# Ten lots of routing instead of six in the last turn of a mixture-of-experts and attention kernel, with its first weighted step at step 5

### Which function is being tuned?

```python
x = x + 0.5 * ffn(layernorm(x))
x = x + attention(layernorm(x))
x = x + 0.5 * ffn(layernorm(x))

# ffn: 32 experts of width 64 in 4 groups, and one shared expert of width 128
scores = sigmoid(x @ gate_w.T); choice = scores + bias
masked = choice where the group is one of the best 2 (sum of its top 2), else 0
idx = top8(masked); w = 2.5 * scores[idx] / (sum(scores[idx]) + 1e-20)
y = sum over the 8 of w * (silu(x @ gate_e.T) * (x @ up_e.T)) @ down_e.T
y = y + (silu(x @ sg.T) * (x @ su.T)) @ sd.T
```

### What was edited?

The routing of turn 3 starts as before with routing steps 0 to 2 at step 10 of turn 2. The other 23 were given out at steps 12, 13, 15 and 16 of turn 2 and step 0 of turn 3; they are now given out over steps 12 to 16 of turn 2 and steps 0 to 3 of turn 3. The first weighted step of turn 3 was step 3 and is now step 5; steps 5 and 6 weigh two pairs each, and no down product stands in steps 5 and 6. TensorE's transposes of the weights and ScalarE's copy of them move from step 1 to step 4, and the masking on GpSimd from step 14 to step 16 of turn 2.

```diff
-FIRST_WEIGHTED = {0: 9}
+FIRST_WEIGHTED = {0: 9, 3: 5}
...
-W_T_AT = ((0, FIRST_WEIGHTED[0] - 1), (1, LAG), (3, 1))
+W_T_AT = ((0, FIRST_WEIGHTED[0] - 1), (1, LAG), (3, FIRST_WEIGHTED[3] - 1))
...
-                        if p == 14:
+                        if p == 16:
                             mask_groups(3)
...
-                        (2, 10): (3, 0, 2), (2, 12): (3, 3, 8), (2, 13): (3, 9, 13), (2, 15): (3, 14, 17),
-                        (2, 16): (3, 18, 22), (3, 0): (3, 23, 25)}
+                        (2, 10): (3, 0, 2), (2, 12): (3, 3, 4), (2, 13): (3, 5, 7), (2, 14): (3, 8, 9),
+                        (2, 15): (3, 10, 13), (2, 16): (3, 14, 15), (3, 0): (3, 16, 17), (3, 1): (3, 18, 21),
+                        (3, 2): (3, 22, 23), (3, 3): (3, 24, 25)}
```

### Where does the old version spend its time?

One profiled execution on the slowest core, in us unless ns is written; L12 is line 12 of the kernel. 1 busy time (PEld: TensorE's weight loads), 2 busy tenths in 40 slices (PEclk: granted clock), 3 DMA queues, 4 the chain that ended last, 5 costly groups with the idle time before them and its releaser, 6 DMA issues.

```text
span 424.7 us, 6047 instructions; the slowest of 8 cores (418.6 to 424.7 us)
## 1 busy us (share of the span) xinstructions
PE 384.0 (90%) x1926; PEld 248.0 (58%) x1926; DVE 269.8 (64%) x643; ACT 213.6 (50%) x512; POOL 197.3 (46%) x166
## 2 busy tenths in 40 slices
PE   6497796999988999999999999998986999889996
PEld 3375464776754565665666566564544567667774
DVE  1387469856876766774777666665575355995555
ACT  3363343446554755663666566563564144445452
POOL 2036676457764446442444444624600066554552
PEclk9889898999999999999999999999997999999999
DMA  5910860000000000001000000030171000000000
GB/s 142 319 67 1 245 250 1 2 1 0 2 0 2 25 3 25 25 27 27 26 27 27 25 25 2 25 101 27 14 243 44 0 2 1 0 2 25 1 2 25
DMA packets 7279, 19.17 MB, mean 45 GB/s; under 512 B 1648, under 2 KB 2544, under 8 KB 6992
## 3 DMA queue, kind: packets, MB, share of 16 engines
q1 hardware_dynamic: 6816, 15.63, 11.5%
q0 software_dynamic: 432, 3.15, 2.3%
HBM read 15.04 MB, written 3.74 MB: 44 GB/s over the span
## 4 chain that ended last, share of the span: by engine, by line
PE 53%; DVE 8%; POOL 5%; issue 5%; DMA 2%; ACT 2%; DVEq 0%; SPq 0%; POOLq 0%; ACTq 0%
PE misc_ps L702 8%; PE gate_or_scores L656 4%; PE out_or_transposed L679 4%; PE up_or_scores L656 4%; PE weights_or_transposed L679 3%; PE qk_ps L436 3%; PE misc_ps L715 2%; PE qk_ps L438 2%; PE qk_ps L437 2%; PE out_or_transposed L436 2%; PE up_or_scores L436 2%; PE out_or_transposed L437 2%; PE out_or_transposed L438 2%; PE up_or_scores L438 2%; PE weights_or_transposed L543 2%
## 5 line engine op out<-in xcount | busy, mean ns | idle before, releaser
L1007 POOL TENSOR_TENSOR hidden_lo<-hidden,hidden_hi 128x512 fp32r<-128x512 f32 x56 | 73.2, 1308 | 72.9 <-ACT hidden_hi L871 72.1
L866 ACT ACTIVATE hidden<-gate_or_scores 128x512 f32<-128x512 f32 x63 | 37.6, 598 | 73.8 <-PE gate_or_scores L438 73.5
L1308 DVE TENSOR_TENSOR hidden<-hidden,up_or_scores 128x512 f32<-128x512 f32 x63 | 43.0, 684 | 40.7 <-PE up_or_scores L438 35.8
L1080 POOL TENSOR_TENSOR swapped<-swapped,rot_q 128x512 f32<-128x512 f32 x16 | 20.4, 1277 | 65.4 <-DVE swapped L1352 65.4
L871 ACT CAST hidden_hi<-hidden 128x512 fp32r<-128x512 f32 x63 | 38.6, 615 | 17.2 <-PE out_or_transposed L438 12.0
L1288 DVE TENSOR_TENSOR hidden<-hidden,weights_or_transposed 128x512 f32<-128x512 f32 x60 | 40.9, 681 | 6.4 <-PE weights_or_transposed L543 6.4
L702 PE MATMUL misc_ps<-e_cols,v 128*64 128x512 f32 (+3 forms) x256 | 40.5, 458 | 2.3 <-DVE xn L1155 1.1
L436 PE MATMUL out_or_transposed<-hidden_hi,w 128*128 128x512 f32 x68 | 36.5, 536 | 2.6 <-POOL hidden_lo L1007 2.5
L1359 DVE TENSOR_REDUCE neg_max<-gate_or_scores 128x1 f32<-128x256 f32 (+2 forms) x64 | 27.5, 480 | 8.8 <-PE gate_or_scores L656 8.7
L933 ACT COPY e_cols<-out_or_transposed 128x512 f32<-128x512 f32 x32 | 18.8, 588 | 27.9 <-PE out_or_transposed L679 27.9
L436 PE MATMUL gate_or_scores<-xn_hi,w 128*128 128x512 f32 x68 | 32.3, 475 | 0.5 <-POOL w L1013 0.5
(11 more groups left out here) (189 smaller groups left out, 895.9 us busy)
## 6 DMA issues: line engine op xcount, KB each, us to landing
inv_bc<-inv_scratch SPq DMA_DIRECT2D x32, 128.0 KB, 2.9
stage<-in_w_ffn SPq DMA_DIRECT2D x2, 768.0 KB, 11.8
stage<-in_w_attn SPq DMA_DIRECT2D x3, 512.0 KB, 6.7
w_split_scratch<-w SPq DMA_DIRECT2D x2, 768.0 KB, 13.3
w_split_scratch<-w SPq DMA_DIRECT2D x1, 1536.0 KB, 14.5
w<-w_split_scratch POOLq DMA_DIRECT2D x2, 768.0 KB, 6.6
w<-w_split_scratch POOLq DMA_DIRECT2D x1, 1536.0 KB, 10.7
stage<-in_w_ffn SPq DMA_DIRECT2D x2, 576.0 KB, 9.5
```

The lines of the kernel that those rows point to most:

```text
L866: nc.scalar.activation(hidden_at(k)[:], gate_ps[k % 2][:], ACT.Silu).then_inc(silu_done, 1)
L1007: tt(lo[:], hidden_at(k)[:], hi[:].bitcast(F32), ALU.subtract).then_inc(lo_up, 1)
L1080: tt(swapped[kind][:], swapped[kind][:], rot[kind][:, T:], ALU.mult).then_inc(sin_up, 1)
L1308: nc.vector.tensor_mul(h[:], h[:], up_ps[k % 2][:]).then_inc(up_used, 1)
```

### What were the times without the change?

| | |
|---|---|
| measured times, three runs | 426.58, 432.77, 436.79 us; median 432.77 |
| the profiled execution | 426.45 us, span of its slowest core 424.7 us |
| TensorE busy | 384.0 us, 90% of the span |
| VectorE busy | 269.8 us, 64% |
| ScalarE busy | 213.6 us, 50% |
| GpSimd busy | 197.3 us, 46% |
| TensorE in the chain that ended last | 53% of the span; VectorE 8%, GpSimd 5% |

### What was predicted before the run?

TensorE was taken as the bound, except where VectorE is late; gaps of 3.19 us less 1.1 staying and 1.0 new gave about 1 us less, 431.8 us from the median 432.77, 425.6 from the fastest run; likeliest 430.5, range 425.0 to 435.0.

### Faster or slower?

New time over old: 0.9929, so faster.

The changed kernel took 423.82 us (median of 19 runs, 421.97 to 428.2). The kernel before, run beside it 19 times, took 427.31 us (median). The ratio is 0.9929 with a 95% interval of 0.9911 to 0.9947: faster by 0.7%, or about 3.0 us (2.3 to 3.8). It compares only the fast runs of each kernel, so it is not quite the ratio of the two medians. The prediction had 430.5 us and a range of 425 to 435 us.

A forecast was written before the change was run, and what follows sets the result against it.

The forecast's parts named there:

- TensorE is the bound and has three gaps: TensorE waits for VectorE at turn 2 steps 14 (1.69 us) and 15 (0.73), and before the transposes (0.77): 3.19 us.
- The gap before the transposes goes wholly: TensorE's 0.77 us wait before the transposes of the weights goes, with smaller lots and three more steps.
- The first two gaps will not go; 1.1 us of them stays: Waits before the broadcast of the weights, turn 2 steps 14 and 15: 1.1 us of gaps instead of 2.42.
- The double steps cost 1.0 us: Steps 5 and 6 of turn 3, weighing two pairs each through one bank, bring new waits of 0.5 us each.
- About 1 us less: Sum for the whole kernel: 3.19 - 1.1 - 1.0, about 1 us less.
- The likeliest case is 430.5 us, range 425 to 435: Whole kernel's time; the sum gave 431.8 us from the median 432.77, 425.6 from the fastest run; within 2%: chance 0.96.

### Why was the prediction right or wrong?

The main cause of the gain: while GpSimd runs one of its subtractions of 1.3 us, a small `TENSOR_TENSOR` or `TENSOR_SCALAR` of VectorE between SBUF tiles that starts meanwhile does not finish before it. In the kernel before, two large lots of routing took three such holds (0.94, 1.30 and 0.97 us instead of about 0.2), VectorE came late with its weighing, and TensorE, the bound, lost 2.76 us in two steps. With only three of these subtractions cut to 32 of their 512 columns and the large lots kept, the stretch from TensorE's last broadcast of a norm to the end fell from 74.3 to 71.6 us, which is as short as the change makes it (71.5 to 71.7 us). GpSimd's masking, which the change moves as well, stood there where it stood before. The change reaches the same without touching GpSimd: its lots take at most 1.55 us, each with at most one hold, and TensorE did not wait for VectorE behind any of them. The timed gain, 3.0 us (2.3 to 3.8), agrees with the 2.7 us of the stretch.

The Trainium skill, "SBUF — State Buffer", "Who interferes with whom", states that a VectorE instruction with two SBUF inputs contends with a GpSimd instruction that reads SBUF, and that the one that issues second is blocked until the other is done. By that rule, the traces agree: the held `TENSOR_TENSOR` operations, which read two SBUF inputs, end within 0.1 us of the subtraction's end, and the multiplications with one operand in PSUM ran at 0.69 us beside it. The operations of 0.97 us before and 0.83 us after were held in the same way and are `TENSOR_SCALAR`, with one tensor as input. Beside the same subtractions a `TENSOR_REDUCE` took 0.22 us and four `MAX8` 0.47 us, no longer than alone.

Point by point:

- "TensorE is the bound and has three gaps": right. The gaps were in the place and of the size read, and all three went. Their price was read too low, 3.19 us by the idle marks against 3.69 us by the starts of the steps, as overlapping records cover 0.16 us of a wait.
- "The gap before the transposes goes wholly": right, 0.93 us by the starts.
- "The first two gaps will not go; 1.1 us of them stays": wrong, and this is the step that failed. The prediction had seen the hold itself, but charged most lots with 0.8 us for it and made those at steps 12, 13 and 15 of turn 2 from 1.6 to 1.8 us long. Measured, they took 1.55, 0.81 and 1.20 us, and nothing of the gaps stayed. The holds in the small lots were mostly shorter, as what counts is where a subtraction stands when the lot starts: the operation that had taken 1.30 us took 0.17, others 0.43 and 0.56 us, and the one at step 12 kept its 0.95. With eight subtractions cut short in the changed kernel its stretch stayed at 71.5 to 71.7 us: the holds still there were free.
- "The double steps cost 1.0 us": right as a sum, 0.99 us; it was 0.1, 0.7 and 0.2 us over three steps rather than 0.5 us in each of two. With only the first weighted step and the transposes delayed, the gain before the transposes and this cost cancelled, 74.3 to 74.5 us against 74.2 to 74.4.
- "About 1 us less": the sum should have been 2.7 us; 1.1 us of the difference is the gap that did not stay, 0.5 us the low reading of the gaps.
- "The likeliest case is 430.5 us, range 425 to 435": wrong, and mostly for its base. It was hung on the median of three scattered runs, 432.77 us; nineteen runs gave 427.31 us, near the profiled execution's own 426.45 us. From there the forecast of 1 us less would have been 426.3 us, the measured one was 423.82 us. So 4.2 us of the miss is the base and 1.6 us the two terms above; the last 0.9 us is what the two medians differ by beyond the stretch, 3.5 against 2.7 us, inside the interval of 2.3 to 3.8 us. The range also had no room for what happened: from the fastest of the three runs, 426.58 us, all gaps gone and the double steps paid gives 424.4 us, below its lower end.

The delay is not idle weight, though it gains nothing alone. With the first lots made smaller, so that all stood in six steps in a row, but the transposes still at step 1, the old gaps went and new ones of 1.02 and 2.93 us came, the stretch took 74.8 us at best, and the ratio was 1.0011 (0.9968 to 1.0054). The delay gives the chain three more steps to finish in, and it is the holds that need them: the same kernel with eight of GpSimd's subtractions cut short took 71.7 to 71.8 us without the delay.

With one large lot put back into the changed kernel the stretch grew by 1.9 us, yet the timed ratio, 0.9932 (0.9903 to 0.9962), was as low as that of the change. That is scatter of the slowest core, as far as the record goes: the mean span of the eight cores was 420.9 us there, against 419.0 us for the change and 422.3 us for the kernel before.

What stays open: the runs show which kinds of VectorE operation are held and until when, but not why a `TENSOR_SCALAR` with one input is held and a `TENSOR_REDUCE` is not.

### What carries over to other kernels?

Before dividing a chain of small VectorE operations more finely, look at which of them are long, and whether they end with a GpSimd operation: there the time may sit, not in their number (here all but 0.1 us of 2.76 us). Give a side chain lots that fit the idle time of a step with one such hold in each, and a deadline that leaves a free step or two. When a kernel is bound by TensorE, price a wait by the distance between the starts of equal steps, not by idle marks, and measure a local change on a stretch that begins just before it.

### What did the runs show that was not expected?

A gap on TensorE can cost more than its length. In the kernel with the smaller lots alone the gap of 2.93 us was followed on five of the eight cores by some 3.4 us at half clock, and those cores took 76.4 us for the stretch, the three others 74.8 us. The windows view of core 0, which had been idle from 376.9 to 379.9 us (granted clock is the third number from the end):

```profile
380.00:381.00 1.00, 1.00 (x7) 0.84 (x7) 0.80 (x2) 0.58 (x1) 0.00 (x0) 0.78 0.00 0
381.00:382.00 1.00, 1.00 (x4) 0.79 (x3) 0.30 (x1) 0.00 (x0) 0.00 (x0) 0.50 0.06 16
...
383.00:384.00 1.00, 1.00 (x4) 0.71 (x4) 0.00 (x0) 1.00 (x2) 0.00 (x0) 0.51 0.00 0
384.00:385.00 1.00, 1.00 (x6) 0.82 (x5) 0.69 (x1) 0.06 (x1) 0.86 (x1) 1.00 0.00 0
```

A granted clock of 0.50 is 1.2 GHz, 1.00 is 2.4 GHz; the core lost 76.4 - 74.8 = 1.6 us by it. The gap was the same on all eight cores, 2.92 to 2.96 us, so its length does not tell the five from the three. This was read in one execution; over the timed runs of that kernel the mean granted clock of all cores was 0.975, against 0.979 for the kernel before. The gaps of 1.7 us and less in the kernel before, in that with the delay alone and in that with a large lot put back were followed by no such fall: the granted clock was 1.00 on all their cores from 360 to 392 us.

The Trainium skill, "TensorE: Matmul & The Clock Gate", "What's actually happening", says that the throttled clock is the default and that activity releases it. By that page, the trace agrees in kind: the clock fell after idle time and came back while the engine worked.
